# A float32 state-space block on one core: B, C and dt projected onto both partition halves, a new order of the row's work, and another start

**Profile.** How to read it: one execution, slowest core, us unless ns; L and a number is a source line. 1 busy time by engine, 2 the same in 40 slices (tenths; PEclk the granted TensorE clock), 3 DMA queues, 4 the chain that set the end, 5 groups by cost and what they waited for, 6 DMA issues and landing times.

```text
span 4274.7 us, 116348 instructions
## 1 busy us (share of the span) xinstructions
PE 3972.1 (93%) x44558; PEld 3394.3 (79%) x44558; DVE 3975.5 (93%) x7357; ACT 3319.1 (78%) x5252; POOL 3529.8 (83%) x2566
## 2 busy tenths in 40 slices
PE   0279999999999999999999999999999999999996
PEld 0268888888888888888888888888888888888886
DVE  8789999999999999999999999999999999999992
ACT  0068888888888888888888888888888888888884
POOL 0158898898889889888888988988898898889885
PEclk9989999999999999999999999999999999999998
DMA  9301111111111111111111111111111111111111
GB/s 393 136 20 39 39 39 40 38 39 46 39 38 39 39 39 39 45 40 37 41 39 39 39 44 35 41 42 38 39 39 41 36 41 44 39 39 39 40 29 34
DMA packets 115201, 213.40 MB, mean 50 GB/s; under 512 B 20064, under 2 KB 86496, under 8 KB 111584
## 3 DMA queue, kind: packets, MB, share of 16 engines
q1 hardware_dynamic: 114656, 205.97, 15.4%
HBM read 155.57 MB, written 50.33 MB: 48 GB/s over the span
## 4 chain that ended last, share of the span: by engine, by line
PE 67%; DVE 15%; issue 9%; POOL 4%; ACT 3%; DMA 1%; DVEq 0%; POOLq 0%; SPq 0%; ACTq 0%
PE shared L1118 18%; PE conv L1118 13%; PE shared L1157 10%; PE shared L1198 4%; PE shared L1208 4%; PE shared L1287 4%; PE ybank L1252 3%; PE ybank L1232 3%; PE shared L1265 3%; PE shared L1135 3%; DVE acc L839 2%; DVE yboth L787 2%; POOL S L448 2%; POOL R L405 2%; PE shared L1218 2%
## 5 line engine op out<-in xcount | busy, mean ns | idle before, releaser
L405 POOL TENSOR_TENSOR R<-dAs,cst 128x1024 fp32r<-128x1024 f32 x384 | 731.4, 1905 | 347.8 <-DVE sm L941 280.7
L839 DVE SCALAR_TENSOR_TENSOR acc<-conv,wcv,acc 128x504 f32<-128x504 f32 x1152 | 817.2, 727 | 51.3 <-ACT acc L608 27.2
L843 DVE SCALAR_TENSOR_TENSOR acc<-conv,wcv,acc 128x504 f32<-128x504 f32 x1152 | 817.0, 732 | 6.8
L474 POOL TENSOR_TENSOR yboth<-ya,yboth 128x512 f32<-128x512 f32 x384 | 496.1, 1292 | 79.8 <-ACT ya L547 79.4
L428 POOL TENSOR_TENSOR L<-L,G 128x512 f32<-128x512 f32 x384 | 493.7, 1292 | 3.2 <-ACT L L662 3.1
L967 DVE TENSOR_TENSOR yboth<-ybank,Xboth 64x512 f32<-64x512 f32 (+1 forms) x576 | 396.1, 688 | 103.3 <-PE ybank L1252 91.4
L481 POOL TENSOR_TENSOR ylo<-yboth,yhi 128x768 fp32r<-128x768 f32 x256 | 470.9, 1850 | 8.0 <-ACT yhi L556 8.0
L608 ACT ACTIVATE acc<-conv,bcv,wcv 128x512 f32<-128x512 f32 x384 | 297.2, 774 | 155.9 <-DVE acc L869 155.9
L1118 PE MATMUL conv<-xhi,win_lo 128*128 128x512 f32 x1152 | 369.7, 429 | 32.6 <-DVE acc_bc L843 13.4
L547 ACT ACTIVATE ya<-shared,bet,gam 128x512 f32<-128x512 f32 x384 | 299.2, 779 | 118.9 <-POOL yboth L474 78.3
L439 POOL TENSOR_TENSOR Xboth<-Xboth,dt 128x1024 f32<-128x1024 f32 x192 | 366.2, 1907 | 10.8 <-ACT Xboth L628 5.3
(11 more groups left out here) (131 smaller groups left out, 10634.6 us busy)
## 6 DMA issues: line engine op xcount, KB each, us to landing
xt<-in_x_channels_dram SPq DMA_DIRECT2D x64, 768.0 KB, 4.2
xres<-in_x_dram SPq DMA_DIRECT2D x512, 96.0 KB, 2.4
out_dram<-xres SPq DMA_DIRECT2D x512, 96.0 KB, 2.2
yboth<-in_x_channels_dram SPq DMA_DIRECT2D x8, 2048.0 KB, 9.8
acc<-in_x_channels_dram SPq DMA_DIRECT2D x8, 2048.0 KB, 9.7
Xboth<-in_x_channels_dram SPq DMA_DIRECT2D x8, 2048.0 KB, 9.7
yboth<-in_L_conv_W_in_dram SPq DMA_DIRECT2D x2, 790.0 KB, 9.1
Xboth<-in_W_out_dram SPq DMA_DIRECT2D x1, 1152.0 KB, 8.4
```

Of the source, the lines that this page charges most:

```text
L405: pool.tensor_tensor(R[:, :, :, :].rearrange("p s h l -> p (s h) l"), a, tri.unsqueeze(1).to_broadcast([128, 16, W]), ALU.mult).then_inc(s ...
L474: pool.tensor_tensor(yz[:, m], ya[:, :], yz[:, m], ALU.mult).then_inc(sem["yp"], 1)
L839: return dve.scalar_tensor_tensor(out=a[:, :, 1:W], in0=s3[:, :, 0:W - 1], scalar=weight(ky, 0), in1=a[:, :, 1:W], op0=ALU.mult, op1=ALU.add)
L843: return dve.scalar_tensor_tensor(out=a[:, :, 0:W - 1], in0=s3[:, :, 1:W], scalar=weight(ky, 2), in1=a[:, :, 0:W - 1], op0=ALU.mult, op1=A ...
```

**Starting point.**

- median of 3 runs: 4280.39 us (4280.05 to 4280.48)
- profiled execution: 4276.6 us, its span 4274.7 us
- TensorE (PE) busy: 3972.1 us, 93% of the span, 44558 matmuls
- its weight loads (PEld): 3394.3 us, 79%
- VectorE (DVE) busy: 3975.5 us, 93%
- ScalarE (ACT) busy: 3319.1 us, 78%
- GpSimd (POOL) busy: 3529.8 us, 83%
- chain that ended last: PE 67%, DVE 15%, issue 9%, POOL 4%, ACT 3%, DMA 1%
- mean granted TensorE clock: 0.991

**Task.**

```python
def block(x, W_in, W_conv, b_conv, dt_bias, A_log, D_param, gamma, beta, W_out):
    v = group_norm(x, G=32, eps=1e-5)              # mean and variance over H, W and the group's channels
    zxbcdt = v.reshape(Bsz, L, C) @ W_in           # 384 -> 768 (z) + 768 (x) + 16 (B) + 16 (C) + 12 (dt)
    z, xBC = zxbcdt[..., :768], zxbcdt[..., 768:768 + 800]
    dt = softplus(zxbcdt[..., 1568:] + dt_bias)
    xBC = silu(depthwise_conv3x3(xBC.reshape(Bsz, H, W, 800), W_conv) + b_conv)
    x_inner, B_state, C_state = split(xBC)         # 12 heads of 64; B and C of 16, shared by the heads
    A = -exp(A_log)
    # in chunks of 64 tokens (one image row), segsum = masked differences of cumsum(A dt):
    Y_diag = einsum("bclhn,bcshn,bhcls,bcshp->bclhp", C, B, exp(segsum(A dt)), x_inner * dt)
    states = einsum("bclhn,bhcl,bclhp->bchpn", B, decay_states, x_inner * dt), then carried from chunk to chunk
    Y_off = einsum("bclhn,bchpn,bhcl->bclhp", C, states, exp(A_cumsum))
    y = Y_diag + Y_off + x_inner * D_param
    y = layer_norm(y) * gamma + beta
    return x + (y * silu(z)) @ W_out
```

**Patch.** B, C and dt get columns of their own in the split W_in. `project_halves` projects them with channels on partitions and puts the tokens of even pairs of images on partitions 0 to 63 and those of odd pairs on 64 to 127 (B at 0, dt at 16, C at 32 of each half), so that their tiles are 112 partitions x 256 columns where they were 48 x 512. `bc_dt_tokens` and `bc_channels` are gone; `take_dt` copies the dt rows and `dt_tokens` transposes them to tokens. At the start, x's blocks come ahead of the weights, ScalarE and GpSimd split the weights, the last block comes in four parts, VectorE normalises row 0 by channel tile, and TensorE multiplies weights by each other into a bank that nobody reads (`warm_up`), 56 times ahead of the group sums and 36 times behind them. Row 0 leaves out the taps that would carry from a row above, and the last row those that would carry to one below. The order of each engine's list and of `FILLS` is new throughout; of it only a piece of TensorE's is shown. W_out is loaded behind x and split later.

```diff
 GR = NH // 4
 BC = MT
-B0, C0 = 0, 32
+B0, C0, DT0 = 0, 32, 16
 BCP = C0 + NS
-WIN = 2 * DI
-NBC = 2 * NS + NH
+HALF, TOKH = 64, TOK // 2
+BCR, DTR = HALF + BCP, HALF + DT0 + NH
+WBC = 2 * DI + HALF
+WIN = WBC + BCR
 GN_EPS, LN_EPS = 1e-5, 1e-5
 SERIES = [1.0, 0.3333333775018531, 0.19999444177248896, 0.14308298374678582, 0.10715370333592751, 0.12144779166538663]
...
         wout_lo = sb("wout_lo", [128, MT, C], F32R)
-        wbc = sb("wbc", [128, KC, NBC])
-        bctok = sb("bctok", [128, PR, 128])
         wcv = sb("wcv", [128, MT, 9])
...
-        wcv_bc = sb("wcv_bc", [BCP, 9])
+        wcv_bc = sb("wcv_bc", [BCR, 9])
         bcv = sb("bcv", [128, MT])
-        bcv_bc = sb("bcv_bc", [BCP, 1])
+        bcv_bc = sb("bcv_bc", [BCR, 1])
         gam = sb("gam", [128, MT])
...
         acc = sb("acc", [128, 2, MT, TOK])
-        acc_bc = sb("acc_bc", [BCP, 2, TOK])
+        acc_bc = sb("acc_bc", [BCR, 2, TOKH])
         xc = sb("xc", [128, 2, TOK])
-        xc_bc = sb("xc_bc", [BCP, TOK])
-        thin = sb("thin", [NS, TOK])
-        bcB, bcC = xc_bc[B0:B0 + NS, :], thin[:, :]
+        xc_bc = sb("xc_bc", [BCR, TOKH])
+        bcC = [sb(f"bcC{n}", [BCR, TOKH]) for n in range(2)]
+        dtv = sb("dtv", [DTR, TOKH])
...
         spare = [yboth[:, BROWS * TOK:], accs[:, BROWS * TOK:]]
-        wst = [spare[k % 2][:, 0:W_in.shape[1]] for k in range(KC)]
-        wost = Xboth[:, 0:MT * C].rearrange("p (m n) -> p m n", n=C)
-        bnst = spare[0][:, 0:KC * B * NBLK * 6].rearrange("p (k b n s) -> p k b n s", k=KC, b=B, n=NBLK)
+        wst = [v[:, 0:2 * DI] for v in (xt[:, :, :].rearrange("p k n -> p (k n)"), spare[1], xt[:, :, :].rearrange("p k n -> p (k n)"))]
+        wtail = ya[:, 0:KC * (W_in.shape[1] - 2 * DI)].rearrange("p (k n) -> p k n", k=KC)
+        wost = yboth[:, 0:MT * C].rearrange("p (m n) -> p m n", n=C)
+        tails = [(0, NS, WBC + B0), (NS, 2 * NS, WBC + C0), (2 * NS, 2 * NS + NH, WBC + DT0)]
+        NBLOCK = KC * NBLK
...
-                sp.dma_start(stage[n % 3], xch[128 * k:128 * k + 128, BROWS * blk:BROWS * blk + BROWS].rearrange("p h n -> p (h n)")
-                             ).then_inc(s_chunk[n % 3], 16)
-
-            for n in range(KC * NBLK):
+                parts = TAIL if n == NBLOCK - 1 else 1
+                rows = BROWS // parts
+                for i in range(parts):
+                    at = BROWS * blk + rows * i
+                    sp.dma_start(stage[n % 3][:, rows * i * TOK:rows * (i + 1) * TOK],
+                                 xch[128 * k:128 * k + 128, at:at + rows].rearrange("p h n -> p (h n)")).then_inc(
+                                     s_chunk[n % 3] if parts == 1 else s_part[i], 16)
+
+            for n in range(NBLOCK):
                 if n == 2:
-                    sp.wait_ge(s_wsplit, 2)
-                    sp.dma_start(wst[2], W_in[256:384, :]).then_inc(s_wst[2], 16)
-                    sp.wait_ge(s_wosplit, 2)
-                if n == 3:
+                    for k in range(2):
+                        sp.dma_start(wst[k], W_in[128 * k:128 * k + 128, 0:2 * DI]).then_inc(s_wst[k], 16)
+                    sp.dma_start(wtail, W_in[:, 2 * DI:].rearrange("(k p) n -> p k n", p=128)).then_inc(s_wtail, 16)
+                if n == 6:
...
                         sp.dma_start(dst[:, :], v.rearrange("(a h) -> a h", a=1).to_broadcast([128, NH])).then_inc(s_small, 16)
-                    sp.wait_ge(s_wsplit, 4)
+                if n == 12:
+                    sp.wait_ge(s_wsplit, KC + 3)
                     sp.dma_start(gmat, groups.rearrange("p (k j c) -> p k j c", k=KC, j=KC)).then_inc(s_grp, 16)
                 load_block(n)
+            sp.wait_ge(s_stat, B * (NBLOCK - 2))
...
+            for k in range(KC):
+                pool.wait_ge(s_whi, k + 1)
+                pool.tensor_tensor(win_lo[:, k, 0:2 * DI], wst[k], win_hi[:, k, 0:2 * DI].bitcast(F32), ALU.subtract).then_inc(s_wsplit, 1)
+            for n, (a, b, at) in enumerate(tails):
+                pool.wait_ge(s_whi, KC + n + 1)
+                pool.tensor_tensor(win_lo[:, :, at:at + b - a], wtail[:, :, a:b], win_hi[:, :, at:at + b - a].bitcast(F32),
+                                   ALU.subtract).then_inc(s_wsplit, 1)
             pool.wait_ge(s_pow, 1)
...
             pool.wait_ge(s_prep, 2)
             pool.wait_ge(s_gn, 2)
-            pool.wait_ge(s_init, 5)
+            pool.wait_ge(s_init, 6)
+            pool.wait_ge(s_wosplit, 1)
+            pool.wait_ge(sem["xl"], 1)
...
+            for k in range(KC):
+                act.wait_ge(s_wst[k], 16)
+                act.activation(win_hi[:, k, 0:2 * DI], wst[k], ACT.Copy).then_inc(s_whi, 1)
+            act.wait_ge(s_wtail, 16)
+            for a, b, at in tails:
+                act.activation(win_hi[:, :, at:at + b - a], wtail[:, :, a:b], ACT.Copy).then_inc(s_whi, 1)
             act.wait_ge(s_const, 16)
-            act.wait_ge(s_small, 16 * 12)
+            act.wait_ge(s_small, 16 * 15)
...
+                if n.first():
+                    for k in range(KC):
+                        if k < KC - 1:
+                            act.wait_ge(s_x0, k + 1)
+                        else:
+                            act.wait_ge(sem["xn"], 2)
+                        last = act.activation(xhi[:, n.parity, k], xt[:, k], ACT.Copy)
+                        if k < KC - 1:
+                            last.then_inc(s_x0hi, 1)
+                    last.then_inc(sem["xh"], 1)
+                    return
...
+            def take_dt(t):
 
                 if not t.exists():
                     return
-                wait(act, "dtT_mm", t, 1)
-                wait(act, "cv_mm", t.back(1), 1)
-                src = bank_of("dtT", 0, t)[:, 0:PR * NBC].rearrange("p (a n) -> p a n", a=PR)[:, :, 0:2 * NS]
-                act.activation(bctok[:, :, 0:64].rearrange("p a (s n) -> p a s n", s=2)[:, :, :, 0:NS],
-                               src.rearrange("p a (s n) -> p a s n", s=2), ACT.Copy).then_inc(sem["bct"], 1)
+                wait(act, "cv_mm", t, 1)
+                wait(act, "dtT_mm", t, 0)
+                act.activation(dtv[:, :], conv_bank(t, BC)[0:DTR, 0:TOKH], ACT.Copy).then_inc(sem["dtv"], 1)
 
             def silu_bc(r):
 
...
                 wait(act, "bcg_mm", r, 0)
-                act.activation(bcC, xc_bc[C0:C0 + NS, :], ACT.Silu).then_inc(sem["bc_act"], 1)
+                for n, at in enumerate((0, HALF)):
+                    last = act.activation(bcC[n][at:at + NS, :], xc_bc[at + C0:at + C0 + NS, :], ACT.Silu)
...
             dve.memset(wcv_bc[:, :], 0.0).then_inc(s_init, 1)
             dve.memset(bcv_bc[:, :], 0.0).then_inc(s_init, 1)
-            dve.memset(bctok[:, :, :], 0.0).then_inc(s_init, 1)
-            dve.memset(S[:, :, :, :], 0.0).then_inc(s_init, 1)
-            dve.wait_ge(s_init, 4)
-
-            spans = [(0, 2 * DI, 0)]
-            for k in range(KC):
-                if k == 2:
-                    dve.wait_ge(s_wout, 16)
-                    dve.tensor_copy(wout_hi[:, :, :], wost).then_inc(s_wosplit, 1)
-                    dve.wait_ge(s_wosplit, 1)
-                    dve.tensor_tensor(wout_lo[:, :, :], wost, wout_hi[:, :, :].bitcast(F32), ALU.subtract).then_inc(s_wosplit, 1)
-                dve.wait_ge(s_wst[k], 16)
-                for n, (a, b, at) in enumerate(spans):
-                    dve.tensor_copy(win_hi[:, k, at:at + b - a], wst[k][:, a:b]).then_inc(s_wsplit, 1)
-                dve.wait_ge(s_wsplit, 2 * k + 1)
-                for n, (a, b, at) in enumerate(spans):
-                    dve.tensor_tensor(win_lo[:, k, at:at + b - a], wst[k][:, a:b],
-                                      win_hi[:, k, at:at + b - a].bitcast(F32), ALU.subtract).then_inc(s_wsplit, 1)
+            for w in (win_hi, win_lo):
+                dve.memset(w[:, :, 2 * DI:WIN].bitcast(F32), 0.0).then_inc(s_init, 1)
+            dve.memset(S[:, :, :, :], 0.0)
+            for v in bcC:
+                last = dve.memset(v[:, :], 0.0)
+            last.then_inc(s_init, 1)
+            dve.wait_ge(s_init, 5)
 
             dve.wait_ge(s_const, 16)
...
+            stats = 0
+            for n in range(NBLOCK):
                 k, blk = n // NBLK, n % NBLK
-                dve.wait_ge(s_chunk[n % 3], 16 * (n // 3) + 16)
-                v = stage[n % 3].rearrange("p (h b w) -> p b h w", h=BROWS, b=B)
-                for b in range(B):
-                    dve.bn_stats(bnst[:, k, b, blk], v[:, b]).then_inc(s_stat, 1)
+                parts = TAIL if n == NBLOCK - 1 else 1
+                rows = BROWS // parts
+                for i in range(parts):
+                    if parts == 1:
+                        dve.wait_ge(s_chunk[n % 3], 16 * (n // 3) + 16)
+                    else:
+                        dve.wait_ge(s_part[i], 16)
+                    v = stage[n % 3][:, rows * i * TOK:rows * (i + 1) * TOK].rearrange("p (h b w) -> p b h w", h=rows, b=B)
+                    for b in range(B):
```

(222 more changed lines are left out.)

278 lines of the change are left out of this document (136 added, 142 removed), and 19 rows, old and new, of the table FILLS.

**Predicted.** TensorE was taken to bound the rows; 48 us from the rows and 30 us from the start made 78 us, 4280 to 4202 us. Slower case 4343 us; steady idle time might also shrink by up to 30 us.

**Outcome.** The kernel needs nearly the same time, 0.16% more.

The changed kernel took 4286.8 us (4283.83 to 4289.43, 20 runs) against 4279.93 us of the kernel before in the same runs: a ratio of 1.0016, 95% interval 1.0009 to 1.0022. It is slower by 6.9 us of medians (0.16%), where 78 us less had been forecast.

What follows compares the result with a forecast made beforehand.

Steps and rivals of the forecast that it cites:

- 48 us from TensorE's work in the rows: Rows on TensorE: net 0.75 us less work a row, 48 us over 64 rows.
- 30 us from the start: Start, wholly on the chain: 12 us from statistics, some 5 from row 0's normalisation and first product, some 13 from clock and taps.
- TensorE bounds the rows, with VectorE 1.7 us behind: Steady rows: of 1000 us TensorE is busy 985.29 and VectorE 958.46; a row takes 62.5 us, TensorE working 61.5.
- the B/C product now waits for the next row's low part: Rows, strongest way to end slower: TensorE 2.2 us idler per row, 141 us in all, giving 4343 us.
- Forecast 0.75 us less: TensorE per row: removes 2.61 and 0.44 us, adds 2.2 and 0.2, gives back about 0.1; net 0.75 us.
- 0.12 forecast from half of a 512-column one: TensorE's 18 added matmuls of 256 columns: half of 0.230 us is 0.115, estimated 0.12 each, 2.2 us a row.
- VectorE's taps of B and C: VectorE's 8 B/C operations a row lose half their 504 columns from 728 ns: 0.3 us each, 2.4 us a row.
- 12 us had been given to the statistics: Start: statistics, running until 145.2 us, gain 12 us without the weights' split ahead on VectorE and with the last block in four parts.
- 5 us had been given to row 0's normalisation and first product by channel tile: Start: doing row 0's normalisation and first product by channel tile takes off some 5 us.
- 13 us had been given to the clock and to the taps that row 0 leaves out together: Start: clock kept warm (0.86 from 160 to 220 us) and row 0's three needless taps per tile gone, some 13 us.

**Why the prediction missed.**

**What was forecast.** 4202 us, 78 us less than before: 48 us from TensorE's work in the rows, 30 us from the start. Measured were 6.9 us more. In the profiled spans the start gained 40 us, the rows lost 42 and the end lost 8.

**The main cause of the rows' loss, shown.** The rows grew because two small VectorE operations were held up by GpSimd on the way to something that TensorE now waits for. The new order of VectorE's list puts operations of the softplus, of 48 elements on each partition, among the taps while GpSimd is at work. With both inputs in SBUF they did not run beside GpSimd's instructions: two of them took 1.09 and 1.90 us a row, each to the end of GpSimd's instruction, where the form takes 0.2 us in GpSimd's idle time. They lay on the chain to the low part of the next row (`xlo`), which the new layout's B/C product needs, and TensorE waited 0.72 us a row for it. The kernel before lost more time to such holds (one operation of 1.73 us in the mean, one of 1.02; VectorE's steps of the softplus took 6.3 us a row together, against 4.9), but in its rows TensorE never waited for the low part. With only three of these small operations moved behind the taps, where at most the first meets GpSimd, the kernel took 4239.3 us, 47.5 us less than the changed kernel and 0.95% less than the one before; the row fell from 63.16 to 62.42 us, the wait was gone, and VectorE's share of the chain fell from 31% to 7%. That is all of what the rows had lost, and about half of the distance between 4202 and 4286.8 us. The Trainium skill, "SBUF — State Buffer", section "Who interferes with whom", says that a VectorE instruction with two SBUF inputs contends with a GpSimd instruction that reads SBUF, that whoever comes second waits for the whole instruction, and that with at most one SBUF input, outside the two-port modes, there is no contention. The trace agrees in both directions: the two operations above, a GpSimd instruction of 1.9 us that took 3.50 when VectorE's subtraction began 0.01 us ahead of it, the taps, with one operand in PSUM, at 0.73 us all along, and the layer norm's statistics, with one SBUF input, at 0.41 us beside GpSimd. Casts and operations with a constant, with one SBUF input too, were held up as well (three casts 3.06 us instead of 0.33, one multiplication by a constant 1.73 us instead of 0.19); whether they ran in a two-port mode no run shows.

**"TensorE bounds the rows, with VectorE 1.7 us behind": the step that failed.** It was read from busy sums, 985 and 958 us in 1000. From it the forecast took TensorE's saved work off each row, with the idle time left as it was. Instead TensorE worked 0.53 us less a row and idled 1.2 us more (2.13 us against 0.92). Busy time counts a stalled operation as busy and says nothing of who waits for whom. VectorE's busy time fell by 3.5 us a row (59.9 to 56.4 us; 2.4 were forecast), and yet its share of the chain doubled, from 15% to 31%, because the B/C product now hung on an operation late in VectorE's list, behind the two held ones. The prediction named this wait as the way to end slower, "the B/C product now waits for the next row's low part", with 2.2 us more idle time a row, but did not count it in its sum; that the wait would come from GpSimd's hold on small operations it did not see.

**TensorE's work per row: the size was right, the time did not follow.** Forecast 0.75 us less, measured 0.53 (61.56 to 61.03 us), and 0.75 (60.81 us) once TensorE no longer waited for the low part. The 18 matmuls of 256 columns took 2.35 us, 0.131 each, against 0.12 forecast from half of a 512-column one. Even without that wait the saving did not reach the row: 62.42 us against 62.48 before, as TensorE idled 1.61 us against 0.92. It still waited 0.77 us for the normalised y, 0.29 us twice between its own products and 0.27 us for the addition of dt's bias. This is the other half of the miss, some 0.7 us in each row. Which of the order and the layout forces these was not settled: the old list, with the moves that the layout forces, took 5215 us with 5.7 us of waiting for the low part, but it is one order of many.

**VectorE's taps of B and C.** Half the columns took 473 ns where 728 were taken before: the direction right, the amount 0.25 us each instead of 0.3, for the eight operations 2.0 us a row instead of 2.4.

**The start: larger than forecast, for another reason.** 12 us had been given to the statistics; they began 11.7 us earlier (13.4 us against 25.1) but ended only 4.2 us earlier (141.0 against 145.2): in the chain they wait for blocks of x whose transfers take 14.2 and 16.6 us while the weights come in beside them, where others in it take 9.6 to 9.8. 5 us had been given to row 0's normalisation and first product by channel tile; from the end of the statistics to the first tap of row 0's first tile of x it took 22.6 us against 34.1, 11.5 us less, with the token product and the transposes of B and C gone from that path too. So that tap came at 163.6 us against 179.3, 15.7 us earlier. 13 us had been given to the clock and to the taps that row 0 leaves out together. Taking the unread products out cost 2.2 us up to row 0's output product and 2.8 us in the median, so what they kept up was small: the granted clock between 160 and 220 us is 0.80 with them, 0.77 without them and 0.86 before. Another 24 us were gained from the first tap to row 0's output product. How those divide between the taps left out and the new order was not tried.

**The end.** 8 us more from row 61's output product on, for which the prediction had no term. They stayed (144.9 us against 136.6) when the three small operations were moved, so these are not the cause; what is was not tried.

**The two single moves** show how narrow such an order is. The low part one tap and three operations earlier cost 323 us, since it took GpSimd's idle 2.65 us from small operations that then took 5.67 us instead of under 1; one product moved ahead of two transposes cost 91 us: TensorE no longer waited at the transposes, but stood still for 1.85 us a row further on.

**What to carry over.**

Ask of every small VectorE operation that works on SBUF alone what GpSimd does at that moment, and look in the trace for forms that take several times their usual time: here the price of a held one was not its size but the rest of GpSimd's instruction, and it mattered only where the chain to TensorE ran through it. TensorE idled only 1.5% of a row before the change, and 0.75 us of saved work brought 0.06 us: compare idle time per row as well as busy time, and ask which wait ends last in the new order. A move that removes a visible wait should be judged by what it pushes out of GpSimd's idle windows.

**What the runs showed of the hardware.**

- A 48-element VectorE operation with two inputs in SBUF took 0.2 us beside an idle GpSimd and up to 1.90 us beside a busy one; a layer-norm statistics operation on 256 elements, with one input, took 0.41 us beside either; six casts and subtractions of 16 elements each took 0.68 us in one order and 4.42 us in another.
- TensorE after a wait: behind 4.72 us of idle time nine matmuls of 512 columns took 3.70 us in the chain, against 2.09 us in the steady rows, at a granted clock of 0.60, so most of them ran at the lower of the two clock levels, 1.2 GHz, and the wait cost 1.6 us more than itself.
- The unread matmuls, the last 36 of which fill the 11.0 us right ahead of row 0's first product, saved 1.3 us on it (2.35 us against 3.69 for 18 matmuls, though the profile gives a granted clock of 1.00 over both). Between 160 and 220 us, where TensorE waits for taps between its products, the granted clock was 0.80 with them and 0.77 without.
